# The order of gathers, scatters and weight splits on GpSimd in a mixture-of-experts block

## What was changed

GpSimd's program in each feed-forward layer: five experts' rows are gathered first instead of six. The sixth gather follows the first scatter. The scatter of expert 2 stands ahead of the weight split of expert 5, not behind it, and the last gather ahead of the weight split of expert 6, not behind it. No instruction is added or taken away.

```diff
-                        for e in range(6):
+                        for e in range(5):
                             gather_rows(e)
                         split_low(2)
                         put_rows(0)
+                        gather_rows(5)
                         split_low(3)
                         put_rows(1)
                         split_low(4)
                         gather_rows(6)
+                        put_rows(2)
                         split_low(5)
-                        put_rows(2)
+                        gather_rows(7)
                         split_low(6)
-                        gather_rows(7)
                         put_rows(3)
                         split_low(7)
                         for e in range(4, NE):
                             put_rows(e)
```

## What the kernel has to compute

```python
# T = 4096 rows, E = 8 experts, K = 2 per row, capacity = 640 rows
order = jnp.argsort(~sel, axis=1, stable=True)
dispatch = order[:, :capacity]                 # rows of each expert
xg = xf[dispatch]                              # gather
gate = silu(einsum('ech,ehi->eci', xg, rg))
up = einsum('ech,ehi->eci', xg, ru)
eout = einsum('eci,eih->ech', gate * up, rd)
contrib = eout * (w * valid)[..., None]
routed = zeros_like(xf).at[dispatch.reshape(-1)].add(contrib.reshape(-1, h))
shared = silu(x @ sg) * (x @ su) @ sd
return shared + routed
```

## The kernel as it stood

| what | value |
|---|---|
| time, median of 3 | 1024.89 us (1024.83 to 1028.32) |
| profiled execution, its own time / span | 1023.69 us / 1021.7 us |
| TensorE busy | 918.0 us, 90% |
| VectorE, ScalarE, GpSimd busy | 66%, 56%, 47% |
| gather issue on GpSimd, L400 | 80 of 1073 ns, 0.30 us between two |
| scatter issue on GpSimd, L420 | 80 of 1031 ns, 0.30 us between two |
| granted TensorE clock, 896 to 900 us | 1.00 |
| the same, 904 to 908 us | 0.50 |
| the same, 908 to 912 us | 0.76 |
| the same, 912 to 916 us | 1.00 |
| the same, 960 to 980 us | 1.00 |
| first layer: row turns of two neighbouring experts start at | 175.59 and 193.26 us |

### Profiler output for the unedited kernel

The page is one execution under the profiler, slowest core; times in us unless marked ns, Lnnn a source line. Parts: engine busy times, 40 slices in busy tenths (PEclk is TensorE's granted clock), DMA queues, the critical chain, the costliest instruction groups (busy, mean ns, idle before and its releaser), DMA issues. The chain is left out here.

```text
span 1021.7 us, 16131 instructions
## 1 busy us (share of the span) xinstructions
PE 918.0 (90%) x5419; PEld 680.6 (67%) x5419; DVE 679.2 (66%) x1993; ACT 569.5 (56%) x970; POOL 482.8 (47%) x572
## 2 busy tenths in 40 slices
PE   3999999899963798989899999899599999989998
PEld 2677779899831465656565655555367777989985
DVE  5446667787694767777776777775244574678767
ACT  3553237576513277686767676665445422657752
POOL 2380047768415346464545464523336302777760
PEclk9999999999995699999999999999789999989999
DMA  8152112331240000000000000000132320223218
GB/s 250 42 174 53 35 26 52 94 91 47 75 121 0 2 1 2 2 2 2 1 2 2 1 2 2 2 3 2 30 95 89 107 68 14 52 67 98 66 42 249
DMA packets 79889, 52.76 MB, mean 52 GB/s; under 512 B 13376, under 2 KB 72512, under 8 KB 79808
## 3 DMA queue, kind: packets, MB, share of 16 engines
q1 hardware_dynamic: 73216, 39.81, 13.4%
q0 software_dynamic: 5120, 10.82, 3.8%
q10 hardware_dynamic: 1472, 1.12, 0.4%
HBM read 31.28 MB, written 20.19 MB: 50 GB/s over the span
## 5 line engine op out<-in xcount | busy, mean ns | idle before, releaser
L1397 DVE CUSTOM_DVE_ANT_0 a_unread<-ps,a_causal 128x128 bf16<-128x128 f32 (+3 forms) x512 | 231.3, 488 | 100.1 <-PE ps L1487 97.6
L494 ACT ACTIVATE silu<-ps 128x512 f32<-128x512 f32 (+1 forms) x256 | 132.6, 518 | 253.1 <-PE ps L950 252.5
L785 DVE TENSOR_TENSOR h<-ps,silu 128x512 f32<-128x512 f32 (+1 forms) x256 | 150.8, 589 | 168.5 <-ACT silu L494 163.4
L1339 ACT ACTIVATE a_pm<-ps 128x1024 f32<-128x1024 f32 x160 | 164.1, 1026 | 52.2 <-PE ps L1506 49.9
L1487 PE MATMUL ps<-a_kt,a_qt 128*128 128x128 f32 (+3 forms) x512 | 162.7, 377 | 10.9 <-DVE a_negm L1397 7.8
L1268 POOL TENSOR_SCALAR_AFFINE_SELECT a_pm<-a_pm 128x512 f32<-128x512 f32 (+1 forms) x160 | 89.1, 564 | 133.2 <-ACT a_pm L1339 133.2
L400 POOL DMA_INDIRECT first<-xn_rows,gidx x80 | 85.8, 1073 | 140.2 <-DVE gidx L743 117.0
L1487 PEld LDWEIGHTS ps<-a_kt,a_qt 128*128 128x128 f32 x512 | 86.7, 195 | 86.0 <-DVE a_negm L1397 62.7
L1506 PE MATMUL ps<-a_qt,a_kt 128*128 128x128 f32 (+3 forms) x512 | 112.8, 332 | 3.1 <-DMA a_qt<-a_nmt 3.1
L792 DVE TENSOR_TENSOR h_lo<-h,h_hi 128x320 fp32r<-128x320 f32 (+1 forms) x162 | 100.5, 620 | 0.0
L420 POOL DMA_INDIRECT routed_rows<-second,sidx x80 | 82.5, 1031 | 36.4 <-issue 22.3
(11 more groups left out here) (237 smaller groups left out, 1798.7 us busy)
## 6 DMA issues: line engine op xcount, KB each, us to landing
routed_rows<-zero SPq DMA_DIRECT2D x16, 512.0 KB, 5.6
first<-routed_rows SPq DMA_DIRECT2D x20, 256.0 KB, 5.0
xn_rows<-xn SPq DMA_DIRECT2D x16, 256.0 KB, 2.4
wraw<-rg SPq DMA_DIRECT2D x16, 256.0 KB, 2.9
wraw<-ru SPq DMA_DIRECT2D x16, 256.0 KB, 3.2
wraw<-rd SPq DMA_DIRECT2D x16, 256.0 KB, 4.0
wraw<-routed_rows SPq DMA_DIRECT2D x12, 256.0 KB, 4.5
x<-x_in SPq DMA_DIRECT2D x4, 512.0 KB, 9.4
```

Of the source, the lines that this page charges most:

```text
L494: act.activation(s_[:, n % 2, 0:width(n)], ps[:, 2 * (n % 2), 0:width(n)], ACT.Silu).then_inc(S["silu_made"], 1)
L785: dve.tensor_tensor(h_[:, n % SPLITS, 0:w], ps[:, 2 * (n % 2) + 1, 0:w], s_[:, n % 2, 0:w], ALU.mult)\
L1339: act.activation(pm[q % 2][:, c, :], ps[:, bank:bank + 2, :].rearrange("p b c -> p (b c)"), ACT.Exp, scale=SC).then_inc(A["exp_made"], 1)
L1397: last = dve.tensor_tensor_reduce(out=unread[:, m % 2, part], in0=ps[:, BX + m % 2, part], in1=causal[:, SEQ - keys:SEQ], scale=-1.0, scal ...
```

## On the chip

Change in run time: -0.39%.

The changed kernel took 1022.54 us, the median of 13 runs (1019.49 to 1024.43), beside 1027.15 us of the kernel before on the same chips; the ratio is 0.9961, 95% interval 0.9949 to 0.9973. It is faster by 0.4%, about 4 us. The profiled execution took 1020.40 us with a span of 1018.4 us, 3.3 us less than before.

What follows compares the result with a forecast made beforehand. The prediction took TensorE to set the pace, 12.1 us an expert. Gains of 11.5 and 2.0 us less 2.2 us given back made 11.3 us, so 1024.9 - 11.3 = 1013.6 us, range 1011.3 to 1018.3.

Steps and rivals of the forecast that it cites:

- the wait of 3.2 us for expert 2's low weights and the clock drop behind it go, both layers: At expert 2, 5.9 us in the second layer and 5.6 in the first go as its split ends earlier: 11.5 us gained.
- the wait for the result buffer late in the layer goes: TensorE's 1.3 us wait for the expert output buffer late in the layer goes: up to 2.6 us, 2 counted.
- given back by short waits ahead of experts 3 and 5: Low weights come about 0.4 us late for expert 3, 0.7 for expert 5; over both layers 2.2 us lost.
- the 5.6 us less the wait: The first layer's long distance of 17.7 us is 5.6 us too long; the forecast had all of that go.
- about 0.4 us of waiting come back: Expert 3's split still ends at 912.98 us, but TensorE now wants it at 912.6 us.
- about 0.7 us late: With scatter 2 ahead of it, expert 5's split ends about 0.7 us late.
- the clock drop that the forecast feared: Short waits ahead of experts 3 and 5 each drop the clock, 10.8 us together; with the buffer wait staying, 1026.4 us.

## Review

### Why the prediction missed

The forecast was 1013.6 us, with a range of 1011.3 to 1018.3; the change took 1022.54 us. The direction was right and the size was not: 11.3 us forecast, 3.3 us less span in the profiles and about 4 us by the ratio 0.9961.

**The main cause.** GpSimd's weight splits cost more than GpSimd's own time. While GpSimd subtracts from SBUF to SBUF, VectorE's subtraction `h_lo` (the low part of the hidden values), which also reads two SBUF tiles, is held: 3.27 us instead of 0.48. In the kernel before most of the splits fell where this cost little; in the new order five of the six splits of a layer hold one `h_lo` each for 1.9 to 3.3 us, most of them where TensorE is just about to need it. With the splits moved to VectorE, and all else as in the change, the kernel took 1009.81 us, ratio 0.9855 against the kernel before: every expert then takes 12.1 us. So the splits on GpSimd cost the changed kernel 11.2 us of the experts' time: TensorE turns the next expert's rows once in every expert, and the twelve distances between these turns, six in each layer, are 156.3 us together in the changed kernel and 145.1 us in this one.

Point by point, in the distances between TensorE's row turns of neighbouring experts (12.1 us undisturbed):

| step of the forecast | forecast | measured |
|---|---|---|
| the wait of 3.2 us for expert 2's low weights and the clock drop behind it go, both layers | -11.5 us | -11.2 us |
| the wait for the result buffer late in the layer goes | -2.0 us | -3.0 us |
| given back by short waits ahead of experts 3 and 5 | +2.2 us | +10.9 us |
| sum | -11.3 us | -3.3 us |

*The first step held in its sum.* The long distances of 18.0 and 17.7 us became 12.1 and 12.4 us, with the granted clock at 1.00 where it had been 0.50. But what the forecast put beside the wait down to the clock alone was in the first layer also a held `h_lo`, for which TensorE waited 0.63 us. And the drop does not always come: with only the late part of the change made, TensorE waited the same 3.16 us in the first layer, the granted clock stayed at 1.00, and the distance was 16.7 instead of 17.7 us. By an estimate from these two the drop was worth 1.0 us in the first layer, where the forecast had it at 2.4 us, the 5.6 us less the wait.

*The second held*, and was a little larger: 13.6 us became 12.1 us in each layer.

*The third is the step that failed:* "about 0.4 us of waiting come back" and "about 0.7 us late" counted only when GpSimd's instructions end. Its size, 2.2 us, was met only by luck: TensorE waits 1.2 and 0.8 us for low weights, both times ahead of expert 3 and never ahead of expert 5, and in the second layer GpSimd had stood idle for 1.90 us because VectorE, held, brought the first expert's result late. The other 8.9 us of the 10.9 stand in the same distances as the held `h_lo`: the step took the engines as independent of each other except through semaphores, and left VectorE out. In the second layer the distance with split 2 (held for 3.27 us) is 1.2 us too long, that with splits 3 and 4 (1.91 and 3.27 us, and the 0.8 us wait) 2.3 us, and that with splits 5 and 6 (2.53 and 3.04 us) 2.3 us. Of the 8.9 us the profile puts 4.2 down to waits of TensorE for `h_lo` and 0.9 to waits for `h`, VectorE's product ahead of it; the rest it names no wait for, and that it comes from the holds too is argued from where it stands. No short wait brought the clock drop that the forecast feared: the granted clock is 1.00 among all experts of the changed kernel. The hint was in the profile of before: the group `h_lo` has a mean of 620 ns, where the kernels without splits on GpSimd have 527 to 529, and one of 2.83 us stands at 901.29 us.

*Is it the hold or only the time?* Both, and they hide each other. With two gathers of about the same length in place of each split nothing is held and the kernel took 1017.81 us (ratio 0.9925), 4.0 us less of distances than the change; but then TensorE comes earlier and waits for the low weights for 1.5 us ahead of two experts in the second layer, and for 2.3 us with a clock drop (0.53 from 193 to 196 us) in the first. With the splits cut and nothing in their place the 7.3 us that were left over twelve undisturbed distances went too (1009.46 us, 0.9844). But part of the waits of 1.5 and 2.3 us came from the gathers in place of the splits, which took 0.3 to 0.7 us longer than a split each time. By an estimate from the rows that is 0.9 of the 1.5 us at expert 3, which leaves 0.6 us where the forecast had 0.4; in the first layer it leaves 1.6 of the 2.3 us, so there the forecast was short. The holds thus cost the changed kernel at least 4.0 us; how its 11.2 us part between holds and lateness no run shows exactly.

*The two parts of the change.* With the sixth gather moved alone the kernel took 1019.25 us (0.9943, 0.9924 to 0.9962); with the late part alone (scatter 2 ahead of split 5, gather 7 ahead of split 6) 1023.93 us (0.9982, 0.9972 to 0.9992). The gather is the gain. The late part removes a wait of 1.3 us in each layer, and in exchange moves the splits of experts 5 and 6 away from the moment at which they let VectorE through: with the gather moved as well, they hold it for 2.53 and 3.04 us. In the distances between row turns the gather alone is 1.6 us ahead of the whole change, but the spans of the two profiled executions are both 1018.4 us and the intervals of the ratios overlap, so that one is not settled.

The Trainium skill bears on the cause in "SBUF — State Buffer", section "Who interferes with whom": a VectorE instruction with two SBUF inputs contends with a GpSimd instruction that reads SBUF, and one with at most one SBUF input, outside its two-port modes, does not. The trace agrees with both halves: `h_lo` reads two SBUF tiles and is held for up to 3.27 us, while VectorE's `h`, which reads PSUM and SBUF, took 0.48 us at 924.25 us of the kernel before, in the middle of a split. The Trainium skill also has it, on the same page in section "SBUF: two separate sides", that whichever of the two starts first gets the port pair for its whole instruction. Here the trace differs: `h_lo` is recorded as starting 0.33 us ahead of the split, and is held until both of the split's instructions are over. With the halves of the split apart one starts 0.54 us ahead, more than its own usual 0.48 us, and is held as well. The measurement decides; GpSimd's recorded starts are rough, and this case does not tell whether the port was taken earlier than they show.

Left open: why `h_lo` gets in between the two subtractions (0.93 to 1.00 us, and 1.18 us for the next) where it starts 0.64 to 0.70 us behind the split, and is held to the end of both where it starts from 0.36 us ahead to 0.61 us behind it, or 0.84 us behind it and later (1.9 to 3.3 us). Putting an indirect DMA between the two subtractions did not help (1023.01 us, 0.9977): each caught an `h_lo` of its own.

### What to carry to other kernels

Before moving an elementwise operation about on GpSimd, look at what VectorE does at that moment: here, where both read two SBUF tiles, VectorE's operation ended only 0.34 to 0.37 us behind one of GpSimd's, and a wait for another engine hid it in the kernel before. Look in the profile for a group whose mean is above the duration that its shape has everywhere else. When GpSimd also issues the indirect DMAs of a stage, its elementwise work may be better placed on an engine with time to spare: here 1.4 us more per expert on VectorE brought 1.1% against the changed kernel, more than the order of GpSimd's program could.

### What the runs showed of the hardware

- VectorE subtracts 128x512 fp32 from two SBUF tiles into fp32r in 0.68 us, GpSimd in 1.3 us.
- A VectorE subtraction of 128x320 from two SBUF tiles takes 0.48 us alone and up to 3.27 us beside two GpSimd subtractions of 1.3 us; two that each meet one took 1.73 and 2.21 us. Every held one ends 0.34 to 0.37 us behind the end of a GpSimd subtraction. One recorded as starting 0.54 us ahead of GpSimd's subtraction, at 921.71 us with the halves apart, was held as well.
- GpSimd's indirect DMAs hold no `h_lo`: with the splits on VectorE none of 320 columns is over 0.6 us, though GpSimd issues gathers and scatters all along.
- Of TensorE's clock: behind its waits of 3.2 us in the kernel before the granted clock was 0.50 (1.2 of 2.4 GHz) from 904 to 908 us and from 183 to 186 us; behind one of 2.33 us, with gathers in place of the splits, 0.53 from 193 to 196 us; behind two of 1.5 us in the second layer of that kernel it stayed at 1.00. But behind a wait of 3.16 us in the first layer, with only the late part of the order changed, it stayed at 1.00 too (183 to 187 us), so these waits alone do not tell whether it falls.
